# Feed-forward weights of layers 1 to 3 turned into numbers during layer 0's feed-forward

## The diff under test

Layer 0's feed-forward gets added instructions on every engine but TensorE: the weights of layers 1 to 3 are loaded in slabs, reduced, scaled on ScalarE and turned into f16 numbers on VectorE, with a fixed place in the 64 steps for each; the 21 slabs of numbers are stored to a DRAM scratch. The weight stages of layers 1, 2 and 3 are gone. The row quantisations load the numbers from DRAM, and TensorE and ScalarE transpose them into the weight buffers, on PSUM banks 4 to 7. The loops of `ternary_ffn` and, on TensorE and ScalarE, of `quantised_rows` are written out.

```diff
-def ternary_ffn(k, hT, w, scale, factor):
+def ternary_ffn(k, hT, w, scale, factor, ternary, fp8, int8):
...
+    START = (2, 10, 18, 26, 42)
+    LAST_START = 58
...
+            for g in range(SLABS):
+                load(g)
+            for g in range(LAST):
+                if g + SLABS < LAST:
+                    sp.wait_ge(s.scaled, g + 1)
+                    load(g + SLABS)
+                sp.wait_ge(s.numbers_ready, g + 1)
+                sp.dma_start(stored_slab(k, g), numbers[:, g % 2, :]).then_inc(stored[g % 2], 16)
...
-            with pe.Fori(0, G) as g:
+            for g in range(G):
...
+            def multiply(g):                       # ScalarE
+                m = g // SLABS
+                act.wait_ge(s.inv_ready, m + 1)
+                if m < M3:
+                    if g >= 2:
+                        act.wait_ge(s.numbers_ready, g - 1)
+                    act.activation(whole[:, g % 2, :], nat[:, g % SLABS, :], ACT.Copy, scale=inv[:, m:m + 1]
+                                   ).then_inc(s.scaled, 1)
+                else:
+                    act.wait_ge(s.numbers_ready, g)
+                    act.activation(y, nat[:, g % SLABS, :], ACT.Copy, scale=inv[:, m:m + 1]).then_inc(s.scaled, 1)
+
+            def weights(u):
+                for m in range(M):
+                    every = 1 if m < M3 else 3
+                    j = u - START[m] - 4
+                    if 0 <= j < SLABS * every and j % every == 0:
+                        multiply(SLABS * m + j // every)
...
                     if n:
                         hi(n - 1)
+                    weights(FC * g + n)
                 hi(FC - 1)
...
+            def weights(u):                        # VectorE
+                for m in range(M):
+                    j = u - START[m]
+                    if 0 <= j < SLABS:
+                        absolute(SLABS * m + j)
+                        if j == SLABS - 1:
+                            step_size(m)
+                    j = u - START[m] - 5
+                    if m < M3 and 0 <= j < SLABS:
+                        clip(SLABS * m + j)
+                    if m >= M3 and 0 <= j < 3 * SLABS:
+                        fp8_step(SLABS * m + j // 3, j % 3)
+                if LAST_START <= u < LAST_START + 3:
+                    int8_step(u - LAST_START)
...
                     if n:
                         lo(n - 1)
+                    weights(FC * g + n)
                 lo(FC - 1)
...
+WEIGHT_RING = 4
+def load_weights(k, s, sp, weights, buffer):
+    for i, (g, _, _) in enumerate(weights):
+        if i >= WEIGHT_RING:
+            sp.wait_ge(s.weights_turned, 2 * (i - WEIGHT_RING + 1))
+        sp.dma_start(buffer[:, i % WEIGHT_RING, :], stored_slab(k, g)).then_inc(s.weights_loaded[i % WEIGHT_RING], 16)
...
+def turn_weights(k, s, pe, weights, buffer, banks):
+    for n in banks:
+        i = n // 2
+        if n % 2 == 0:
+            pe.wait_ge(s.weights_loaded[i % WEIGHT_RING], 16 * (i // WEIGHT_RING + 1))
+        if n >= 4:
+            pe.wait_ge(s.weights_copied, n - 3)
+        for b in range(8):
+            j = pe.transpose(k.ps16[:, 4 + n % 4, cols(b, P)], buffer[:, i % WEIGHT_RING, cols(8 * (n % 2) + b, P)],
+                             k.ident[:])
+        j.then_inc(s.weights_turned, 1)
...
-def quantised_rows(k, out, step, floor):
+def quantised_rows(k, out, step, floor, weights):
...
-            with pe.Fori(0, T // R) as i:
+            turn_weights(k, s, pe, weights, slabs, weight_banks(weights, 0, T // R + 1))
+            for i in range(T // R):
+                turn_weights(k, s, pe, weights, slabs, weight_banks(weights, i + 1, T // R + 1))
...
-def fp8_rows(k, out, scale):
+def fp8_rows(k, out, scale, weights):
...
             pe.nop().then_inc(s.turned, 1)
+            turn_weights(k, s, pe, weights, slabs, weight_banks(weights, 0, 1))
...
-            ternary_matrices(k, matrices, k.scale, 1e-5, 0.0, nats)
-        quantised_rows(k, xT, step, 1e-5 / 127.0)
+        quantised_rows(k, xT, step, 1e-5 / 127.0, weights)
...
-            quantised_weights(k, k.i.L2_ffn_w_fc, wfc, k.scale[:, 0:1], "fp8", nats[0], False,
-                              (k.i.L2_ffn_w_proj, nats[1]))
-            quantised_weights(k, k.i.L2_ffn_w_proj, wproj, k.scale[:, 1:2], "fp8", nats[1], True)
-        fp8_rows(k, xT, k.scale[:, 2:3])
+        fp8_rows(k, xT, k.scale[:, 8:9], weights)
...
-        quantised_weights(k, k.i.L3_ffn_weight, w, wscale[:], "int8")
-        quantised_rows(k, xT, step, 1e-12)
+        quantised_rows(k, xT, step, 1e-12, [(20, w, 0)])
```

More of the change, by code:

```diff
@@ L388 @@
 SLAB = 2048
[L391 to L406, removed]
 def ternary_matrices(k, matrices, scales, floor, add, nats, loaded_already=0):
@@ L534, in _, with slab_of, stored_slab @@
                     copy(g - 1)
-def ternary_ffn(k, hT, w, scale, factor):
+def slab_of(w, j):
+    per = SLAB // w.shape[1]
+    return w.rearrange("(r p) c -> p r c", p=P)[:, cols(j, per), :]
+def stored_slab(k, g):
+    return k.numbers[cols(g, P), :]
+def ternary_ffn(k, hT, w, scale, factor, ternary, fp8, int8):
     LAG, Q = 2, 4
     YB = 4
+    GROUP = 64
+    SLABS = 4
+    matrices = ternary + fp8
+    M, M3 = len(matrices), len(ternary)
+    START = (2, 10, 18, 26, 42)
+    LAST_START = 58
+    LAST = SLABS * M + 1
     with stage(k, "ug_ready", "silu_ready", "prod_ready", "hi_ready", "hid_ready",
-               "hid_used", "y_used") as s:
+               "hid_used", "y_used", "loaded0", "loaded1", "loaded2", "loaded3", "stored0", "stored1", "vsteps",
+               "sum_ready", "total_ready", "inv_ready", "scaled", "numbers_ready") as s:
+        loaded = (s.loaded0, s.loaded1, s.loaded2, s.loaded3)
+        stored = (s.stored0, s.stored1)
         silu = s.sb("silu", [P, 3, GT], F32)
@@ L545, in ternary_ffn, with _, load @@
         hid = s.sb("hid", [P, Q, 2, GT], F16)
+        nat = s.sb("nat", [P, SLABS, SLAB], F32)
+        whole = s.sb("whole", [P, 2, SLAB], I32)
+        numbers = s.sb("numbers", [P, 2, SLAB], F16)
+        part = s.sb("part", [P, SLABS * SLAB // GROUP], F32)
+        part2 = s.sb("part2", [P, SLAB // GROUP], F32)
+        sums = s.sb("sums", [P, M], F32)
+        total = s.sb("total", [P, M], F32)
+        inv = s.sb("inv", [P, M], F32)
+        row_inv = s.sb("row_inv", [P, DC], F32)
+        y, bits = whole[:, 0, :].bitcast(F32), whole[:, 1, :].bitcast(F32)
+        @s.block.sync
+        def _(sp):
+            def load(g):
+                matrix = matrices[g // SLABS][0] if g < SLABS * M else int8[0]
+                per = SLAB // matrix.shape[1]
+                sp.dma_start(nat[:, g % SLABS, :].rearrange("p (r c) -> p r c", r=per), slab_of(matrix, g % SLABS)
+                             ).then_inc(loaded[g % SLABS], 16)
+            for g in range(SLABS):
[6 more added lines that the diff above has]
+                sp.dma_start(stored_slab(k, g), numbers[:, g % 2, :]).then_inc(stored[g % 2], 16)
+            sp.wait_ge(s.stored0, 16 * ((LAST + 1) // 2))
+            sp.wait_ge(s.stored1, 16 * (LAST // 2))
+        @s.block.gpsimd
+        def _(pool):
+            for m in range(M):
+                pool.wait_ge(s.sum_ready, m + 1)
+                pool.partition_all_reduce(total[:, m:m + 1], sums[:, m:m + 1], P, RADD if m < M3 else RMAX
+                                          ).then_inc(s.total_ready, 1)
         @s.block.tensor
         def _(pe):
-            with pe.Fori(0, G) as g:
+            for g in range(G):
                 def up(n):
@@ L556, in up @@
                                 i = pe.matmul(k.ps[:, 2 * (n % 2) + j, :], wt[:, c, cols(n, P)],
-                                              hT[:, l, c, bass.ds(g * GT, GT)], start=(l == c == 0),
+                                              hT[:, l, c, cols(g, GT)], start=(l == c == 0),
                                               stop=(l == 1 and c == DC - 1))
@@ L579, in _ @@
         def _(act):
-            with act.Fori(0, G) as g:
+            def multiply(g):
[15 more added lines that the diff above has]
+                        multiply(SLABS * m + j // every)
+            for g in range(G):
                 def hi(n):
@@ L595, in _, with absolute @@
         def _(dve):
-            with dve.Fori(0, G) as g:
+            v = Steps(dve, s.vsteps)
+            def absolute(g):
+                m, j = g // SLABS, g % SLABS
+                dve.wait_ge(loaded[j], 16 * (m + 1))
+                if m < M3:
+                    v.later(dve.tensor_reduce(part[:, cols(j, SLAB // GROUP)],
+                                              nat[:, j, :].rearrange("p (g n) -> p g n", n=GROUP), AX.X, ALU.add,
+                                              apply_absolute_value=True))
+                else:
+                    v.later(dve.tensor_reduce(part[:, j:j + 1], nat[:, j, :], AX.X, ALU.max, apply_absolute_value=True))
@@ new lines, in step_size @@
+            def step_size(m):
```

(129 more changed lines are left out.)

## What the kernel has to compute

```python
def weight_quant(w):                                   # layer 1, three matrices (layer 0: the same idea)
    s = 1.0 / jnp.clip(jnp.mean(jnp.abs(w)), EPS, None)
    return jnp.clip(jnp.round(w * s), -1.0, 1.0) / s
# layer 2, two matrices
scale_w = jnp.maximum(jnp.max(jnp.abs(w)) / 448.0, 1e-6)
w8 = (w / scale_w).astype(jnp.float8_e4m3fn)
# layer 3, one matrix, a step for each row
w_scale = jnp.clip(jnp.max(jnp.abs(weight), axis=1, keepdims=True), 1e-8, None) / 127.0
w_q = jnp.clip(jnp.round(weight / w_scale), -128.0, 127.0).astype(jnp.int8)
...
x = x + jnp.tanh(g_ffn[0]) * _L0_ffn_ref(_layernorm(x), L0_ffn_W_up, L0_ffn_W_gate, L0_ffn_W_down)
x = x + jnp.tanh(g_xattn[1]) * _L1_xattn_ref(...)
x = x + jnp.tanh(g_ffn[1]) * _L1_ffn_ref(_layernorm(x), L1_ffn_w_gate, L1_ffn_w_up, L1_ffn_w_down, ...)
...
```

## The kernel as it stood

| what | value |
|---|---|
| time, median of 3 runs | 4006.91 us (4003.19 to 4008.08) |
| the profiled execution's own time | 4001.78 us |
| its span | 4000.0 us |
| mean granted TensorE clock | 0.879 of full |
| busy over the span: PE, DVE, ACT, POOL | 3024.1, 2748.0, 1869.0, 736.7 us |
| 2145 to 2207 us (layer 1's weights): DVE, ACT, PE busy | 43.67, 43.71, 22.33 us |
| 3103 to 3203 us (layer 2's weights): DVE, ACT, PE busy | 85.83, 13.90, 14.63 us |
| 500 to 870 us (layer 0's feed-forward): PE, DVE, ACT busy | 343.51, 124.03, 88.10 us |
| one fp8 slab on DVE: scale, two bit steps, add, subtract | 1.29, 1.23, 1.23, 2.29, 2.29 us |
| ACT multiplication of a slab of 128 x 2048 (L512) | 2.009 us |

### Its profile

The page is one execution under the profiler, slowest core; times in us unless marked ns, Lnnn a source line. Parts: engine busy times, 40 slices in busy tenths (PEclk is TensorE's granted clock), DMA queues, the critical chain, the costliest instruction groups (busy, mean ns, idle before and its releaser), DMA issues. The chain is left out here.

```text
span 4000.0 us, 66664 instructions
## 1 busy us (share of the span) xinstructions
PE 3024.1 (76%) x21656; PEld 1554.8 (39%) x21656; DVE 2748.0 (69%) x4984; ACT 1869.0 (47%) x2753; POOL 736.7 (18%) x595
## 2 busy tenths in 40 slices
PE   4999579977679999999965477867885137749972
PEld 2444334433346556565643233332112113225541
DVE  4322542326689999999965666443996877988877
ACT  2222422223259999999973333314770112425531
POOL 4222020001210000000022133120115002540102
PEclk9999679999789999999987688878997559969996
DMA  3000300010000000000003000102310200032201
GB/s 126 11 0 0 126 1 0 0 55 11 14 16 11 12 11 6 11 11 11 1 11 129 11 0 0 53 14 61 77 43 19 84 0 0 0 108 49 46 21 45
DMA packets 52277, 120.49 MB, mean 30 GB/s; under 512 B 11312, under 2 KB 14384, under 8 KB 50224
## 3 DMA queue, kind: packets, MB, share of 16 engines
q1 hardware_dynamic: 52144, 118.67, 10.0%
HBM read 72.37 MB, written 8.39 MB: 20 GB/s over the span
## 5 line engine op out<-in xcount | busy, mean ns | idle before, releaser
L1044 DVE TENSOR_REDUCE s_top<-ps 128x1 f32<-128x512 f32 x1024 | 657.0, 683 | 32.4 <-PE ps L939 32.0
L1013 ACT ACTIVATE s_prob<-ps,s_shift,m_sq 128x1024 int16<-128x1024 f32 x512 | 615.2, 1202 | 30.8 <-DVE s_shift L1052 30.8
L939 PE MATMUL ps<-s_ks,s_qs 128*128 128x512 f16 x1024 | 352.0, 386 | 61.6 <-issue 15.6
L944 PEld LDWEIGHTS ps<-ident,s_prob 128*128 128x128 f16 x4096 | 272.9, 98 | 123.5 <-DVE m_o L1062 51.7
L944 PE MATMUL ps<-ident,s_prob 128*128 128x128 f16 x4096 | 314.5, 220 | 0.7 <-ACT s_prob L1013 0.5
L932 PE MATMUL ps<-s_ks,s_qs 128*128 128x512 f16 x1024 | 307.3, 382 | 1.0 <-ACT s_prob L1013 0.5
L242 PE MATMUL ps<-ident,s_parts 128*128 128x128 f16 x1024 | 126.2, 300 | 217.2 <-POOL s_parts L233 214.7
L1019 ACT ACTIVATE s_probT<-ps 128x1024 f16<-128x1024 int16 x256 | 262.1, 1024 | 6.8 <-PE ps L944 6.3
L604 DVE SCALAR_TENSOR_TENSOR s_prod<-ps,scale,s_silu 128x512 f32<-128x512 f32 x64 | 48.0, 750 | 230.1 <-ACT s_silu L588 230.1
L376 DVE TENSOR_TENSOR s_prod<-ps,s_masked 128x512 f32<-128x512 f32 x64 | 44.3, 692 | 218.6 <-POOL s_masked L352 218.6
L242 PEld LDWEIGHTS ps<-ident,s_parts 128*128 128x128 f16 x1024 | 93.9, 136 | 251.8 <-POOL s_parts L233 251.8
(11 more groups left out here) (301 smaller groups left out, 6522.2 us busy)
## 6 DMA issues: line engine op xcount, KB each, us to landing
s_qs<-m_qT SPq DMA_DIRECT2D x144, 128.0 KB, 2.4
s_ks<-m_kT SPq DMA_DIRECT2D x144, 128.0 KB, 2.4
x_sb<-in_x SPq DMA_DIRECT2D x1, 4096.0 KB
s_rows<-in_ctx SPq DMA_DIRECT2D x16, 256.0 KB, 2.9
context_parts<-m_cT SPq DMA_DIRECT2D x1, 4096.0 KB, 17.2
m_nat<-in_L_ffn_W_up SPq DMA_DIRECT2D x4, 1024.0 KB, 9.6
m_nat<-in_L_ffn_W_gate SPq DMA_DIRECT2D x4, 1024.0 KB
m_nat<-in_L_ffn_W_down SPq DMA_DIRECT2D x4, 1024.0 KB, 6.6
```

The costliest lines, as they stand in the source:

```text
L939: pe.matmul(quarter_at(q), qs[:, hb, bass.ds(t * P, P)], ks[:, hb, cols(q, 512)], start=True, stop=True).then_inc(s.top_scored, 1)
L944: j = pe.transpose(turned(half, F16)[:, cols(m, P)], prob[:, u, cols(8 * half + m, P)].bitcast(F16), k.ident[:])
L1013: act.activation(prob[:, u, cols(half, HALF)], pair(half).rearrange("p m n -> p (m n)"), ACT.Exp, bias=shift[:, u:u + 1], scale=sq[:, bass ...
L1044: dve.tensor_reduce(top4[:, u, q:q + 1], quarter_at(q), AX.X, ALU.max).then_inc(s.top_read, 1)
```

## Forecast, written ahead of the run

No one engine was taken to bound the whole kernel; the weight stages stood wholly on the path and TensorE bounded layer 0's feed-forward. Sum: 4006.9 - 177 + 7 = 3837 us, range 3818 to 3862.

## Timing with the edit

Faster: a run takes 4.4% less time than it did.

The changed kernel took 3829.36 us (median of 4, 3825.82 to 3830.2) against 4006.47: the ratio is 0.9557, 95% interval 0.9541 to 0.9574, or 177.1 us less by the medians. The profiled execution took 3829.37 us with a span of 3827.5. That of before took 4001.78, some 5 us under its kernel's median, so the two spans differ by 172.5 us only.

A forecast was written before the change was run, and what follows sets the result against it.

The forecast's parts named there:

- 7 us returned: Whole kernel: 5 us for token-group ends and straight code in layer 0's feed-forward, plus 2 us for loads and exposed ends.
- The weight stages lie on the path for their whole length: Weight stages of layers 1 to 3: each stands by itself, every engine waits at its end; removal saves 63.5, 101.2, 12.2 us.
- The statistics start about 4 us after the stage before, so 177 us are removed: Row statistics of layers 1 to 3: still start about 4 us after the stage before, so about 177 us go.
- The added work fits in a step of the feed-forward, or overruns it by under 1 us and is absorbed: Layer 0's feed-forward: 3.5 us ternary or 2.3 to 2.5 us fp8 fits 3.83 us idle; 4.6 us where matrices meet, absorbed.
- The last product of a group waits behind the added work, 1 to 2 us at each of four ends: Layer 0's feed-forward, ends of the four token groups: the last product waits behind added work, 1 to 2 us each.
- Five us for those ends and for straight code in place of loops: Layer 0's feed-forward: 5 us returned for the waits at token-group ends and for straight code in place of loops.
- Two us for the turns: Row quantisations: turns come back beside the rows, 24 banks in layer 1, 16 in layer 2; 2 us for loads, exposed ends.

## Review

### Why the prediction was right, and where its terms missed

The kernel went from 4006.5 to 3829.4 us, because three weight stages, in which most engines had waited for one, are gone from the path (186 us), and their work came back almost wholly inside time that other engines left idle: with the added work of the feed-forward in place and the old stages kept, the kernel took only 8.3 us more. The forecast was 3837 us: 177 us removed and 7 us returned.

**The weight stages lie on the path for their whole length.** Right. The row statistics now start 0.75 to 1.01 us after VectorE's last work of the stage before, where 67.5, 105.2 and 16.2 us had passed.

**The statistics start about 4 us after the stage before, so 177 us are removed.** This term was mis-sized: 186.3 us were removed. The forecast took VectorE's idle of 3.8 to 4.1 us ahead of the statistics for the price of passing a barrier. In layer 1 VectorE had finished the weight stage at 2205.38 us, while ScalarE still copied until 2208.45, and the statistics started 0.84 us later; in layers 2 and 3 they started 0.8 and 1.0 us after ScalarE's last copy. The pause was mostly the tail of the removed stage and went with it. This is the largest part of the miss of 7.6 us.

**The added work fits in a step of the feed-forward, or overruns it by under 1 us and is absorbed.** Right in the outcome, and it is the step that carried the forecast; the overrun was larger. TensorE's step stayed at 5.18 us. In the two token groups with the fp8 rounding, single silus (ScalarE's activation, one in each step) came 1.1 to 2.8 us late, and the next ones caught up, because TensorE is a step ahead. The forecast had added up VectorE's work alone; ScalarE's multiplication of the next slab (2.0 us) waits for VectorE's numbers of the last one and stands in front of the silu. With the parts of an fp8 rounding put into one step instead of three, the same work cost 49.1 us (3878.5 us). So the room is counted by the step and along the chain that VectorE and ScalarE form in it: that chain was 10.5 us long there.

**The last product of a group waits behind the added work, 1 to 2 us at each of four ends.** Right in kind, and a little high: 0.55, 1.28 and 1.27 us at three ends, and nothing at the fourth, since no weight work stands in the last step. With the last product put ahead of the weight work the three ends measured 9.24 us each, as before the change.

**Five us for those ends and for straight code in place of loops.** The straight code was taken for a cost in the feed-forward, where it cost nothing: with only the loops of the feed-forward written out, its group ends stayed at 9.24 us. The price stood in a stage that the forecast had left out, 4 to 5 us in layer 1's attention: 908.5 and 909.7 us in two profiles of the kernel before, 913.7 after, and 913.9 in the kernel before with only those loops written out (one run, on another chip; it fetched as many instruction packets as the changed kernel, 49 against 45). TensorE's waits at the four restarts of the attention's loop were 3.53, 3.78, 3.79 and 3.93 us (3.69, 3.41, 3.74 and 3.38 in the second profile) and became 4.20, 4.29, 4.49 and 4.37, with three fetched instruction packets instead of two in each. The Trainium skill, in "Runtime: NRT & Kernel Launch", section "Instruction fetch mechanics", says that a taken branch to code outside a small window makes the engine wait until the page of its target has been fetched; the trace agrees, with waits of 3.4 to 4.5 us that no engine and no other transfer ends. That the fetch grows by one packet because the same loop now lies differently over the fetched blocks is the likely reading; it isn't shown, as no run moved the loop alone. The longer waits are 2.3 to 3.1 us in all; most of the rest stands right behind them, over 1 us of it at the fourth, where TensorE ran longer at its lower clock. With the feed-forward's 3.1 us the attention's 4.8 to 6.1 accounts for the 8.3 us that the added work cost when the old stages were kept (4014.8 against 4006.5, interval 6 to 14).

**Two us for the turns** (the loads of the numbers from DRAM, their transposes on TensorE and ScalarE's copies, beside the row quantisations). They cost nothing. VectorE's rows took 34.41 us before and after in layer 1, and 57.74 and 57.77 in layer 2. Put in a stage of their own the same turns cost 55.0 us (3884.4 us).

Together: 186.3 less 3.1 and 4.0 to 5.2 is 178 to 179 us, and 177.1 were measured by the medians. Between single profiles it closes only within the scatter of the stages that weren't changed: the span after is 177.3 us under one profile of the kernel before and 172.5 under the other. The miss is the 9 us too little removed. The 7 us returned came out near the measured 7 to 8 by luck: the turns cost nothing instead of 2, and of what did return more than half fell in a stage where the forecast had put nothing.

### What to carry to other kernels

Work that depends on nothing computed before it can go into the idle time of a stage that another engine bounds, if it is dealt out so that each step's chain stays within that engine's step, or overruns it once in a few steps by less than the lead; a sum over the stage says nothing. Put it behind the step's last hand-over, above all in the last step before a group ends, where no lead is left to absorb it. Take an engine's idle time at a barrier for the tail of the slowest engine until the other timelines have been read, and look at the restarts of loops in later stages when code in front of them has been written out: here they paid for it.

### What the runs showed of the hardware that was not expected

At each restart of the attention's long loop TensorE waited 3.4 to 3.9 us in the kernel before and 4.2 to 4.5 after, and the difference came with code of another stage, which had ended some 450 us before the first restart. Behind the last of these waits TensorE also ran longer at its lower clock: the mean granted clock of the next 10 us was 0.71 instead of 0.83. In the row stage of layer 1 the turns raised the mean granted clock from 0.50 to 0.67, and the stage was no shorter for it, since VectorE bounds it.
